# A two-layer early-fusion transformer: projection bank read out earlier, a rewritten routing chain, and an end in ten groups with three sums on GpSimd

### Which function is being tuned?

```python
h = concat([tokens_of_patches(x), txt], axis=1)
h = h + causal_attention(layernorm(h))            # 16 heads of 16, rotary
h = h + low_rank_ffn(layernorm(h))                # rank 64, gelu
h = h + attention(layernorm(h))                   # rotary with a radius per token, head norm of q and k
x = layernorm(h)
top_logits, top_idx = top_k(x @ gate_w, 2)        # 8 experts
w = softmax(top_logits)
h = h + sum(w[i] * (silu(x @ w1[top_idx[i]]) @ w2[top_idx[i]]) for i in range(2))
```

### What was edited?

In the second layer VectorE reads the projection bank ps_m before it rotates queries and keys, and in both layers the first of two projections of a turn is taken directly after the second maxima of the turn; TensorE issues the weighted sum of slot 1 ahead of the second tile's transpose. In the routing the first block of each expert comes from one product with a triangular matrix and one reduction (one more small load, `below`), both choices go through the place chain together, the lane mask of the second choice is written in three parts that TensorE awaits one by one, and the last small steps are reordered. At the end there are ten groups of one to three tiles in place of eight, and three of the ten pair sums (groups 3, 5 and 7) run on GpSimd.

```diff
@@ -784,9 +785,9 @@
                     doubled(t)
 
                 def projected(t):
-                    rotated(t)
                     if not causal:
                         radius(t)
+                    rotated(t)
 
                 def slot(s, i):
                     ins, outs, mids, done = in_tiles(s), out_tiles(s), mid_tiles(s), tiles_upto(s - 1)
@@ -811,6 +812,8 @@
                             split(outs[0])
                         if has(s + 1):
                             maxes(s + 1, 1)
+                        if two_in and not alone(s):
+                            projected(ins[0])
                         if not causal:
                             for t in late(s - 1):
                                 sums(t)
@@ -825,7 +828,7 @@
                         if two_out or not outs:
                             head_step(s, 1)
                         head_step(s, 2)
-                        if two_in or alone(s):
+                        if alone(s):
                             for t in ins[0:1]:
                                 projected(t)
                         head_step(s, 3)
@@ -1157,10 +1160,10 @@
                         if two_out or alone(s):
                             for t in outs[0:1]:
                                 k_turned(t)
+                        if has(s):
+                            weighted(s, 0)
                         if two_in and not alone(s):
                             x_turned(ins[1])
-                        if has(s):
-                            weighted(s, 0)
                     elif i == 2:
                         if has(s):
                             scores_T(s, 2)
@@ -1368,7 +1371,9 @@
                 xr = sb("xhat_r", [128, NT, D], to=e)
                 lg = sb("lg", [128, NT, NE], to=e)
                 val = sb("val", [128, NT, NE], to=e)
-                hot = [sb(f"hot{i}", [128, NT, NE], to=e) for i in range(2)]
+                hots = sb("hots", [128, 2, NT, NE], to=e)
+                hot = [hots[:, i, :, :] for i in range(2)]
+                below_b = sb("below_b", [128, NE + 1, NE], to=e)
                 taken = sb("taken", [128, NT + 1, NE], BF16, to=e)
                 best = [sb(f"best{i}", [128, NT], to=e) for i in range(2)]
                 idx = sb("idx", [128, NT], to=e)
@@ -1379,8 +1384,8 @@
                 before = sb("before", [1, NBK, NE], to=e)
                 expert_f = sb("expert_f", [1, NBK], to=e)
                 weight = [sb(f"weight{i}", [128, NT], to=e) for i in range(2)]
-                slot_i = sb("slot_i", [128, NT], I32, to=e)
-                part_i = sb("part_i", [128, NT], I32, to=e)
+                slot_i, part_i, rest_i = [sb(n, [128, 2, NT], I32, to=e) for n in ("slot_i", "part_i", "rest_i")]
+                place, part, rest = [sb(n, [128, 2, NT], to=e) for n in ("place", "part", "rest")]
                 in_block = sb("in_block", [128, NT, NBK], to=e)
 
                 in_lane = [xT[:, i, :].rearrange("p (t l) -> p t l", l=BK) for i in range(2)]
@@ -1389,6 +1394,7 @@
                 xhat_ready, diff_done, exp_done = sem("xhat_ready_r", e), sem("diff_done", e), sem("exp_done_r", e)
                 taken_set, taken_ready, ranks_done = sem("taken_set", e), sem("taken_ready", e), sem("ranks_done", e)
                 marks_ready, lanes_done, rows_written = sem("marks_ready", e), sem("lanes_done", e), sem("rows_written", e)
+                LANE_PARTS = (((0, NT),), ((0, 7), (7, 14), (14, NT)))
                 lanes = ps_m[:, 0:2 * NBK].rearrange("p (w j) -> p w j", w=2)
                 ranks = ps_qk[:, 0:(NT + 1) * NE].rearrange("p (t x) -> p t x", x=NE)
                 with nc.Block() as block:
@@ -1434,10 +1440,9 @@
                         link(nc.vector.tensor_scalar(n_i[:, :], ranks[:, NT, :], float(BK - 1), None, ALU.add))
                         link(nc.vector.tensor_scalar(n_i[:, :], n_i[:, :], BK.bit_length() - 1, None, ALU.logical_shift_right))
                         link(nc.vector.tensor_copy(blocks[:, :], n_i[:, :]))
-                        link(nc.vector.memset(first_block[:, 0:1], 0.0))
-                        for x in range(NE):
-                            link(nc.vector.tensor_tensor(first_block[:, x + 1:x + 2], first_block[:, x:x + 1], blocks[:, x:x + 1], ALU.add))
-
+                        link(nc.vector.tensor_tensor(below_b[:, :, :], below[:, :].rearrange("p (x y) -> p x y", y=NE),
+                                                     blocks[:, :].unsqueeze(1).to_broadcast([128, NE + 1, NE]), ALU.mult))
+                        link(nc.vector.tensor_reduce(first_block[:, :], below_b[:, :, :], AX.X, ALU.add))
                         link(nc.vector.scalar_tensor_tensor(out=val[:, :, :], in0=first_block[:, 0:NE].unsqueeze(1).to_broadcast(full), scalar=float(BK),
                                                             in1=ranks[:, 0:NT, :], op0=ALU.mult, op1=ALU.add))
 
@@ -1445,21 +1450,22 @@
                         marked = [128, NT, NBK]
 
                         def on_blocks(x):
-                            return x[:, :].unsqueeze(2).to_broadcast(marked)
-
+                            return x.unsqueeze(2).to_broadcast(marked)
+
+                        link(nc.vector.tensor_tensor(hots[:, :, :, :], hots[:, :, :, :], val[:, :, :].unsqueeze(1).to_broadcast([128, 2, NT, NE]), ALU.mult))
+                        link(nc.vector.tensor_reduce(place[:, :, :], hots[:, :, :, :], AX.X, ALU.add))
+                        link(nc.vector.tensor_copy(slot_i[:, :, :], place[:, :, :]))
+                        link.count(nc.vector.tensor_scalar(part_i[:, :, :], slot_i[:, :, :], BK.bit_length() - 1, None, ALU.logical_shift_right))
+                        link(nc.vector.tensor_scalar(rest_i[:, :, :], slot_i[:, :, :], BK - 1, None, ALU.bitwise_and))
+                        link.count(nc.vector.tensor_copy(part[:, :, :], part_i[:, :, :]))
+                        link(nc.vector.tensor_copy(rest[:, :, :], rest_i[:, :, :]))
                         for i in range(2):
-                            link(nc.vector.tensor_tensor(hot[i][:, :, :], hot[i][:, :, :], val[:, :, :], ALU.mult))
-                            link(nc.vector.tensor_reduce(idx[:, :], hot[i][:, :, :], AX.X, ALU.add))
-                            link(nc.vector.tensor_copy(slot_i[:, :], idx[:, :]))
-                            link(nc.vector.tensor_scalar(part_i[:, :], slot_i[:, :], BK.bit_length() - 1, None, ALU.logical_shift_right))
-                            link(nc.vector.tensor_copy(idx[:, :], part_i[:, :]))
-                            link(nc.vector.tensor_tensor(in_block[:, :, :], on_blocks(idx), block_no[:, :].unsqueeze(1).to_broadcast(marked), ALU.is_equal))
+                            link(nc.vector.tensor_tensor(in_block[:, :, :], on_blocks(part[:, i, :]), block_no[:, :].unsqueeze(1).to_broadcast(marked), ALU.is_equal))
                             nc.vector.tensor_tensor(marks[i][:, :, 0, :], in_block[:, :, :], on_blocks(choice_1[:, i, :]), ALU.mult)
-                            nc.vector.tensor_tensor(marks[i][:, :, 1, :], in_block[:, :, :], on_blocks(weight[i]), ALU.mult)
-                            link(nc.vector.tensor_scalar(part_i[:, :], slot_i[:, :], BK - 1, None, ALU.bitwise_and))
-                            link(nc.vector.tensor_copy(idx[:, :], part_i[:, :]))
-                            nc.vector.tensor_tensor(in_lane[i][:, :, :], idx[:, :].unsqueeze(2).to_broadcast([128, NT, BK]),
-                                                    lane_no[:, :].unsqueeze(1).to_broadcast([128, NT, BK]), ALU.is_equal).then_inc(marks_ready, 1)
+                            link(nc.vector.tensor_tensor(marks[i][:, :, 1, :], in_block[:, :, :], on_blocks(weight[i][:, :]), ALU.mult))
+                            for lo, hi in LANE_PARTS[i]:
+                                nc.vector.tensor_tensor(in_lane[i][:, lo:hi, :], rest[:, i, lo:hi].unsqueeze(2).to_broadcast([128, hi - lo, BK]),
+                                                        lane_no[:, :].unsqueeze(1).to_broadcast([128, hi - lo, BK]), ALU.is_equal).then_inc(marks_ready, 1)
 
                         link(nc.vector.tensor_tensor(before[:, :, :], first_block[0:1, 1:NE + 1].unsqueeze(1).to_broadcast([1, NBK, NE]),
                                                      block_no[0:1, :].unsqueeze(2).to_broadcast([1, NBK, NE]), ALU.is_le))
@@ -1468,12 +1474,12 @@
                         link(nc.vector.tensor_copy(block_expert[:, :], expert_f[:, :]))
 
                         dve.wait_ge(lanes_done, 1)
+                        link.count(nc.vector.tensor_scalar(lane_row[:, :], lanes[:, 0, :], 1.0, -1.0, ALU.max, ALU.add))
                         link(nc.vector.tensor_scalar(empty[:, :], lanes[:, 0, :], 0.0, None, ALU.is_equal))
+                        link.count(nc.vector.tensor_scalar(lane_row[:, :], lane_row[:, :], 1, None, ALU.logical_shift_right))
                         link(nc.vector.tensor_tensor(empty[:, :], empty[:, :], spare_1[:, :], ALU.mult))
```

(30 more changed lines are left out.)

### What did one profiled run look like?

The page is one execution under the profiler, slowest core; times in us unless marked ns, Lnnn a source line. Parts: engine busy times, 40 slices in busy tenths (PEclk is TensorE's granted clock), DMA queues, the critical chain, the costliest instruction groups (busy, mean ns, idle before and its releaser), DMA issues. The chain is left out here.

```text
span 1095.3 us, 26530 instructions
## 1 busy us (share of the span) xinstructions
PE 926.9 (85%) x10691; PEld 605.5 (55%) x10692; DVE 668.0 (61%) x1652; ACT 388.0 (35%) x664; POOL 223.6 (20%) x233
## 2 busy tenths in 40 slices
PE   6378999999978997787989898989973799999990
PEld 4145666666653333365666565666653566666660
DVE  2467677676774678789687678686649122222225
ACT  1044455555422333343444344444313222222210
POOL 1012400100000012231121131221000344444430
PEclk9689999999997997899999899999995899999995
DMA  8120000000000000000000000000009111111218
GB/s 285 58 84 2 3 2 4 2 3 3 2 3 0 1 1 1 1 2 1 2 2 2 1 2 1 2 2 2 2 18 388 40 62 63 62 63 62 67 49 301
DMA packets 26817, 45.20 MB, mean 41 GB/s; under 512 B 6387, under 2 KB 16840, under 8 KB 26712
## 3 DMA queue, kind: packets, MB, share of 16 engines
q1 hardware_dynamic: 14268, 21.84, 5.8%
q0 software_dynamic: 4704, 12.85, 3.7%
q10 hardware_dynamic: 7740, 8.99, 2.4%
HBM read 31.23 MB, written 11.83 MB: 39 GB/s over the span
## 5 line engine op out<-in xcount | busy, mean ns | idle before, releaser
L700 DVE TENSOR_REDUCE nm<-s_ps 128x4 bf16<-128x220 f32 (+1 forms) x160 | 132.1, 842 | 77.8 <-PE s_ps L1067 77.7
L924 ACT ACTIVATE prob<-st_ps 128x660 f32<-128x660 f32 (+1 forms) x128 | 110.1, 860 | 192.8 <-PE st_ps L1098 192.8
L625 POOL TENSOR_TENSOR ru<-ru,rw 128x512 f32<-128x512 f32 x42 | 53.7, 1279 | 366.3 <-DVE rw L671 366.3
L1115 PE MATMUL ps_y<-prob,vblk 128*32 128x165 f32 (+2 forms) x1536 | 100.3, 290 | 2.0 <-DVE xT L708 1.1
L1115 PE MATMUL ps_y<-prob,ones_v 128*32 128x165 f32 (+2 forms) x1536 | 97.2, 284 | 0.0
L1006 PE MATMUL ps_qk<-w_qk,xT 128*128 128x512 f32 x168 | 88.8, 653 | 2.4 <-DVE rw L671 2.0
L704 DVE RECIPROCAL rec<-ps_y 128x165 f32<-128x165 f32 x64 | 75.9, 1186 | 14.8 <-PE ps_y L1115 14.8
L1115 PEld LDWEIGHTS ps_y<-prob,ones_v 128*32 128x32 f32 x1536 | 66.2, 111 | 11.0
L1115 PEld LDWEIGHTS ps_y<-prob,vblk 128*32 128x32 f32 x1536 | 56.3, 110 | 26.8 <-issue 8.3
L1572 POOL DMA_INDIRECT x_in<-x_rows,lane_row x49 | 47.8, 976 | 109.8 <-POOLq L1394 90.9
L1098 PE MATMUL st_ps<-nmT,sel 128*128 128x165 bf16 (+2 forms) x768 | 68.9, 226 | 0.0
(11 more groups left out here) (261 smaller groups left out, 1754.1 us busy)
## 6 DMA issues: line engine op xcount, KB each, us to landing
w<-in_w SPq DMA_DIRECT2D x16, 512.0 KB, 10.6
hx<-in_txt SPq DMA_DIRECT2D x1, 2688.0 KB, 15.6
yr<-y_rows SPq DMA_DIRECT2D x3, 768.0 KB, 9.9
yr<-y_rows ACTq DMA_DIRECT2D x3, 768.0 KB, 10.7
x_rows<-xhat_r ACTq DMA_DIRECT2D x2, 896.0 KB, 12.4
wide<-in_patches SPq DMA_DIRECT2D x3, 592.0 KB, 6.1
out<-yr SPq DMA_DIRECT2D x3, 384.0 KB, 7.9
out<-yr ACTq DMA_DIRECT2D x3, 384.0 KB, 6.6
```

The source lines that it names most:

```text
L625: nc.gpsimd.tensor_tensor(ru[t % NRU][:], ru[t % NRU][:], rw[t % 2][:], ALU.add).then_inc(roped, 1)
L700: nc.vector.tensor_reduce(y, x, AX.X, ALU.max, negate=True).then_inc(max_done, 1)
L924: nc.scalar.activation(prob[g % 2][:, :, 0:WE], st_ps[:, :, 0:WE], ACT.Exp, scale=HD ** -0.5).then_inc(exp_done, 1)
L1115: mm = nc.tensor.matmul(ps_y[r:r + 32, T * i + q0:T * i + q1], vblk[b % 2][:, c, u, :] if i == 0 else ones_v[:, :], prob[g % 2][:, j, o:o ...
```

### What were the times without the change?

| | |
|---|---|
| time, median of 3 runs | 1096.41 us (1095.9 to 1099.11) |
| the profiled execution | 1097.11 us, span 1095.3 us |
| TensorE (PE) busy | 926.9 us, 85% of the span |
| VectorE (DVE) busy | 668.0 us, 61% |
| ScalarE (ACT) busy | 388.0 us, 35% |
| GpSimd (POOL) busy | 223.6 us, 20% |
| mean granted TensorE clock | 0.935 of full speed |

### Faster or slower?

Run time went down by 1.2%.

| | before | after |
|---|---|---|
| median | 1097.44 us (4 runs, 1095.9 to 1099.11) | 1084.19 us (4 runs, 1080.41 to 1086.99) |
| ratio | | 0.9877, 95% interval 0.984 to 0.9913 |
| the profiled execution | 1097.11 us, span 1095.3 us | 1080.41 us, span 1078.6 us |

The account below looks back on a forecast made before the run. TensorE's waits for bank ps_m were taken to bound the second layer's two-tile blocks, and transfers the end. Second layer 12 us net, routing about 1.7, end about 0.3: together 14, from 1096.4 to 1082.5 us, between 1076 and 1091.5.

Parts of the forecast that it names:

- The second layer: Two-tile blocks of the second attention layer: reading ps_m early makes TensorE's four waits almost vanish; 12 us net.
- three quarters of 15.9 us of waiting: Second attention layer: the share of TensorE's waits for bank ps_m counted as time saved, as neither engine was full.
- 1 us for the slow matmuls behind it: Second attention layer: added gain of about 1 us for the slower matmuls seen behind TensorE's stall.
- The feared opposite: Two-tile blocks, both layers: early rotation makes VectorE hold TensorE; 12 us become a loss of 4, about 1100 us; slower 0.03.
- The first layer: First attention layer: a loss of 1 us, because its splits are pushed back.
- The routing: Routing: one-column sums (1.52 us) become two instructions, place chain walked once, half a microsecond between product batches goes; about 1.7 us.
- 84 one-hot products: Routing: the second 42 products queue behind the first on TensorE, so splitting the last lane mask saves only half a microsecond.
- The end: Final reads and writes: transfers take 21 us whatever VectorE does; finer groups and GpSimd sums bring about 0.3 us.
- earlier stores: End of the kernel, part of the slower case: small competing transfers cost 2 us more.

### Why was the prediction right in its sum, and where its terms were off?

**The main cause.** The kernel got faster because VectorE reads the projection bank ps_m out right after the projection, and no longer behind 5 us of other work. With that one move alone, and nothing else of the change, the kernel took 1077.21 us beside 1097.27 us (ratio 0.9812, interval 0.9796 to 0.9829), the three stretches of the second layer that hold a two-tile turn got 18.8 us shorter, and TensorE's wait for the bank fell from 15.9 to 2.1 us. Putting the weighted sum ahead of the transpose alone shortened them by 3.5 us and left waits of 3.1 to 3.8 us. The early rotation and TensorE's new order add nothing to the readout: the full change takes 17.9 us from these stretches, 0.9 less than the readout alone.

**The second layer was mis-sized: 13 us forecast (12 us after 1 us off for the first layer), 17.9 us in the trace.** The prediction named the wait, its reason and its remedy, and then counted three quarters of 15.9 us of waiting and 1 us for the slow matmuls behind it. Both terms were too small. Behind each of the three long waits the two halves of the next weighted sum took 1.86 us (one of the six 1.76) in place of 1.04 and 1.01, about 4.9 us in all and not 1; the granted clock there was 0.50 in one of these turns, and it stayed at 1.00 once the wait was gone. The Trainium skill's page "TensorE: Matmul & The Clock Gate" (Part 1) knows two levels of this clock, 1.2 and 2.4 GHz; the trace agrees, with 0.50 of full speed in the window behind the wait and 1.00 once the wait was gone. And the waits turned into time one for one: the readout alone took 13.8 us off them, which with the 4.9 us makes nearly all of its 18.8 us. The quarter that the prediction held back was not needed; VectorE too had idled, for 4.46 us in one of these turns, and after the change it goes through that turn almost without a gap. In the full change each turn gave back 5.6 to 6.3 us. The feared opposite, that the early rotation makes VectorE hold TensorE, shows only as 2.5 us more of waiting for row maxima (7.6 us beside 5.1). The first layer, priced at 1 us, took 0.4, 0.5 and 2.2 us more in three traces with its changed code, so that term is open.

**The routing was mis-sized: 1.7 us forecast, 2.95 us in the trace of the change.** The eight one-column sums became two instructions of 0.23 us, as forecast, and the products started 0.9 us earlier. The reading that failed is that of the 84 one-hot products: they were said to queue on TensorE, so that only the gap of half a microsecond between their two batches would go. In the old routing it was VectorE's second lane mask that set the start of the second batch. With the readout moved alone, the first batch took 6.90 us instead of 7.68, the gap grew from 0.53 to 1.31 us, and both together still took 13.13 us (13.14 before). In the new routing the second mask begins 6.5 us after the first instead of 8.2, and the products run in one piece: 11.33 and 11.31 us in two traces, and 12.89 us in a third, where the granted clock in the second 4 us was 0.64 and not 1.00. So 1.4 to 3.0 us is what the traces bear out. How much of it is the single walk of the place chain and how much the split mask was not tried.

**The end: the step that failed.** Forecast was a gain of 0.3 us from finer groups and sums on GpSimd, with the argument that 8.1 MB at the rate of the transfers takes 21 us whatever VectorE does. The end took 28.89 us instead of 26.53, 2.4 us more. With ten groups and every sum on VectorE it took 26.26 us, with eight groups 26.50 us. So the argument held for the groups (0.2 us, and no loss by their earlier stores, which the prediction had feared at 2 us) and failed for the sums on GpSimd, which cost 2.6 us. Two things show in the timeline. A sum of 128x768 takes GpSimd 1.79 to 2.34 us and VectorE 0.96 us, and VectorE goes through the groups in order: it stood idle for 3.87 and 1.76 us ahead of two of GpSimd's groups, where with all sums of its own it waited 2.07 and 0.23 us, for the loads alone. And when both engines add at once, one holds up the other: VectorE's sum that began at 1069.08, during GpSimd's sum of 1068.29 to 1070.28, took 2.02 us and ended 0.8 us after GpSimd had finished; GpSimd's 2.34 us overlapped a VectorE sum that had begun 0.27 us before it, beside 1.79 us with VectorE idle. The Trainium skill's page "SBUF — State Buffer" (Who interferes with whom) states this as a rule: a VectorE instruction with two SBUF inputs and a GpSimd instruction that reads SBUF share a port, and the one that comes first keeps it to its end. The trace agrees, with 2.02 beside 0.95 us. The stores then came late and the transfer rate fell to 214 GB/s in a slice near the end, where the all-VectorE version held 382 to 389 GB/s up to its last, partly filled slice. A stretch bound by transfers stays so only while the sums that feed the stores keep pace.

**The sum.** The gain of 13.25 us in the medians lies beside a forecast of 14. The agreement is partly luck: by the traces the second layer was under-counted by 5 us and the routing by 1.2, the end over-counted by 2.7, and the run-to-run spread does the rest. The profiled pair differs by 16.7 us.

**What stays open.** The medians do not follow the sum of the stretches to the us. The readout alone, without the routing, has the lowest median of all (1077.21 us), while the change without GpSimd's sums has 1081.83 us on the same chip, although in the traces its turns, routing and end together are 2.4 us better than those of the readout alone. By the medians the rest of the change brings no gain beside the readout. In the traces the start (up to the first softmax reciprocal) differs from one execution to the next, 89.0 us at a granted clock of 0.87 to 95.0 us at 0.78, and so does the feed-forward stage, 150.6 to 156.6 us; whether this explains the medians was not tried, since only one execution of each kernel has a trace.

### What carries over to other kernels?

When an engine idles for a bank, look how late the reader stands in its own order: a readout of 0.3 us behind 5 us of unrelated work cost 6 us per turn, because idling also brought the slow clock, and moving the 0.3 us was worth more than the rest of the change. Price a wait of TensorE as the idle time plus the slow matmuls behind it, read from the granted clock of the next windows. When two batches of matmuls seem to queue on TensorE, look whether an idle gap stands ahead of the second: 0.53 us of it was enough to tell that VectorE set the pace. Before moving elementwise work to an idle GpSimd, compare its time per instruction with VectorE's, see whether VectorE waits for it in order, and whether both read SBUF at once.

### What was not expected of the hardware?

The granted clock of a stage with broken TensorE work differs between executions of the same code. In the feed-forward stage the clock was 0.80 in 15 us of the trace of the change and 1.00 at the same place (105 us behind the last softmax reciprocal of the first layer) in a run of the change with the old end, whose code up to there is the same (stage times 156.18 and 150.61 us):

```profile
428.34:443.34 15.00, 13.05 (x64) 5.77 (x63) 9.96 (x43) 7.41 (x12) 2.72 (x4) 0.80 0.00 1
```

```profile
430.00:445.00 15.00, 11.42 (x75) 5.34 (x74) 11.63 (x46) 7.94 (x15) 2.72 (x3) 1.00 0.00 0
```

The kernel with ten groups and no GpSimd sums has that stage in the same code too and took 156.23 us. The start, up to the first softmax reciprocal, takes longer at a lower clock in the six traces: 89.04 us at 0.87, 90.14 at 0.85, 91.79 and 91.84 at 0.81, 94.13 and 95.02 at 0.78. Differences of a few us between two executions are therefore no evidence for an edit unless they lie in the stretch that was edited.
